# A four-layer Flamingo block on one core: the last feed-forward of layer 0 in free PSUM banks, the last head root on ScalarE, the key tables ahead of the attention

## The chip, the cores and the metric

The kernel runs on one core of one Trainium2 chip. The metric is the device time of one execution in microseconds, the median of several runs. A core has TensorE (PE; PEld are its weight loads), VectorE (DVE), ScalarE (ACT), GpSimd (POOL) and SyncE (SP, which here only issues DMAs). Each engine works through its own list of instructions in order; semaphores couple the lists.

## The reference, cut to what matters

The sizes are batch 4, sequence 256, width 256. Every step adds into a residual x.

```
x = x + tanh(g_xattn[0]) * mlstm(layernorm(x), ctx)      # 16 heads of 16; per head: hn = (h - mean) * rsqrt(var + 1e-6)
x = x + tanh(g_ffn[0])   * W2 gelu(q(W1 layernorm(x)))   # 1024 wide; q rounds to steps of 0.1 and clips
x = x + tanh(g_xattn[1]) * attention(layernorm(x), ctx)  # 16 heads of 128, 4 KV heads, 512 keys,
                                                         # RMS norm and rotary positions on queries and keys
x = x + tanh(g_ffn[1])   * experts(layernorm(x))         # 8 experts, one per token
```

Everything is float32. The rotation needs tables: cos and sin of every position, multiplied by the weights of the RMS norm. The key tables hold 16 tiles of positions and the query tables 8.

## The kernel before, in words

The program is a series of blocks, and a block begins on every engine when the one before it has ended on all: a first layer norm, the gate rows of the mLSTM, then `mlstm_and_ffn` (layer 0), `gqa_attention` (the attention of layer 1), and `experts`.

`mlstm_and_ffn` is a pipeline over the four batches, written out by hand: step k (0 to 5, `steps`, L401) does the heads of batch k, the normalisation of the heads and the first part of the feed-forward of batch k-1 ("ffn"), and the rest of batch k-2 ("rest"). The steps with nothing to overlap are the last two. At step k = 4 there are no heads left. Its lists are:

- ScalarE (L483): the Sin of all position angles (L486, 128x2048), the squares of the centred heads (L500), the copy of the turned layer norm `lnTb` (L508), the copy of the turned layer norm for the attention, `lnT2` (L514), and the four GELUs (L520).
- GpSimd (L440): variance + eps (`hve`, L450), then the power -0.5 in two halves (`rsqrt_heads`, L429, with `rs_done`), the same for the layer norms (`rsqrt_ln`), and for each quarter the last step of the rounding (L468).
- VectorE (L666): sums and division of the heads, `variance` (L608), `add_heads` (L612: scale by the root and the weights, add into X), `ln_stats` and `ln_normalise` of batch 3 (n = 0, for the feed-forward), `add_ffn` (L659) of batch 2, `ln_stats` and `ln_normalise` of batch 2 (n = 1, for the attention), then `clip` and `quantise` of the four quarters of the up projection.
- TensorE (L818): `down` of batch 2 (L806: 16 accumulating products, all into the bank `fps[:, 0]`), `turn(3, 0)` into the same bank, hence behind `x_done[1]`, `turn(2, 1)` into `fps[:, 1]`, `up(3, n)` for the four quarters (L791) into the two banks of `fps` in turn. At k = 5 there follow `down(3)`, which waits for all four GELUs (L810), and `turn(3, 1)`.

The PSUM banks of the heads (`sps`, two banks, and `eps_`, two) stand idle after the last heads.

The weights w1 and w2 of the feed-forward come in an earlier block; w2 lies in `last[:, 0:2048]`, where the attention later puts the cosines of the keys (`kcos`). The sines (`ksin`) lie where the angles (`ang`, `turns`) were. wq and wo are loaded at the start of `mlstm_and_ffn` by `loads_beside_heads` (L2099), on SP's queue, ahead of the stores of the projected context `ctx_kv`; these stores are done long before the block ends.

`gqa_attention` begins with a first part for batch 0: five tiles r = 0 to 4 (four of keys, one of queries). For each tile: ScalarE copies the projection to `raw` and squares it (L1155; the first two tiles come from `ctx_kv` by DMA), VectorE sums the squares and rotates (`rope_first` L1264, `rope_second` L1282), GpSimd makes the inverse norm and scales the keys by it (`inverse_norm` L1110), TensorE turns the tile (L1446). Before that, VectorE makes four key tables (L1346, helpers `rope_cos` and `rope_sin`, L941 and L948), GpSimd three of the four query tables (L1133), and VectorE the fourth behind tile 0 (L1352). TensorE projects through three banks in turn and is at most two or three tiles ahead. SP loads `raw` and `vin` (rows of V) and then, in `load_early` (L2125), the router, the ids, the fill of `sorted_x` (16.4 MB) and the gate weights. The scores of the first two heads follow (L1480), then 32 units a batch; unit i = 8 begins the products with wo (L1517).

## Time and profile before

| | us |
|---|---|
| median of three runs | 806.04 |
| lowest and highest run | 801.3, 806.13 |
| the profiled execution | 802.99 |
| its span, first to last instruction | 801.3 |
| TensorE busy in it | 710.6 |
| mean granted TensorE clock | 0.947 |

All rows come from the profiled execution. Times in them are microseconds from the start of its span, and L12 is line 12 of the kernel before. In a timeline a row shows start, duration, engine, line, operation, the tile written and the tiles read, the shape and the count of merged instructions; brackets give the idle time of the engine before it and what ended that. In windows, the granted clock is a share of 2.4 GHz.

### The profile page before, as it was taken

The page shows a single profiled execution, that of the slowest core. Times are in us where ns is not written, and L with a number is a line of the kernel's source. Part 1 is how long each engine was busy: PE and PEld are TensorE (multiplying, and loading weights), DVE is VectorE, ACT ScalarE, POOL GpSimd, SP SyncE. Part 2 cuts the span into 40 slices and gives each one's busy share as a digit, 9 for nine tenths or more (in the row PEclk, how much of TensorE's full clock was granted, in tenths as well). Part 3 has the DMA queues.
Part 4 walks back from the last instruction along what each step waited for, and adds up shares of the span by engine and source line. Part 5 has one row for each costly group of instructions (what it writes and reads, how often), then busy time and mean ns, then how long its engine had stood idle before and what let it go on. Part 6 is the DMA issues. An engine that isn't in the chain of part 4 may idle for free. (4 is left out here: it accounts for less than half of the span.)

```text
span 801.3 us, 11006 instructions
## 1 busy us (share of the span) xinstructions
PE 710.6 (89%) x3696; PEld 530.3 (66%) x3696; DVE 539.7 (67%) x1256; ACT 367.5 (46%) x742; POOL 296.6 (37%) x434
## 2 busy tenths in 40 slices
PE   3899999998555699999999998999989999679996
PEld 2356777777432478877688785778766888546664
DVE  5535576764548698987988987989879887423332
ACT  1422332323113566665656775666657666211110
POOL 1011534353237343461544543445715443201111
PEclk9799999899786899999999999999999999889999
DMA  6931100000029991100001100001030045060000
GB/s 206 366 133 40 40 1 2 1 0 1 0 66 326 315 335 62 53 2 1 0 15 35 33 2 0 1 27 54 1 106 0 15 160 169 21 211 10 16 15 9
DMA packets 25974, 57.11 MB, mean 71 GB/s; under 512 B 3600, under 2 KB 13202, under 8 KB 25248
## 3 DMA queue, kind: packets, MB, share of 16 engines
q1 hardware_dynamic: 23840, 52.94, 19.8%
q0 software_dynamic: 1360, 3.21, 1.1%
q8 instruction: 30, 0.49, 0.3%
q10 hardware_dynamic: 720, 0.27, 0.2%
q14 instruction: 24, 0.20, 0.1%
HBM read 49.01 MB, written 25.07 MB: 92 GB/s over the span
## 5 line engine op out<-in xcount | busy, mean ns | idle before, releaser
L1141 POOL TENSOR_SCALAR c_probs<-c_probs,c_inv 128x512 f32<-128x512 f32 x128 | 89.1, 696 | 217.7 <-DVE c_inv L1311 217.0
L1197 ACT ACTIVATE c_probs<-c_sps,c_bias,c_scale 128x512 f32<-128x512 f32 x128 | 99.6, 778 | 106.2 <-DVE c_bias L1306 104.8
L1299 DVE TENSOR_REDUCE c_nmax<-c_sps 128x1 f32<-128x512 f32 x128 | 87.6, 684 | 39.9 <-PE c_sps L1480 39.1
L1316 DVE TENSOR_TENSOR c_PTl<-c_tps,c_PTh 128x512 fp32r<-128x512 f32 x128 | 87.4, 683 | 7.1 <-ACT c_PTh L1202 7.1
L1504 PE MATMUL c_ops<-c_PTh,c_Vh 128*128 128x256 f32 x256 | 86.8, 339 | 4.7 <-ACT c_attnT L1209 2.5
L1429 PE MATMUL c_pps<-later,last 128*128 128x512 f32 x152 | 75.0, 618 | 2.3 <-DVE e_where L1694 2.3
L1202 ACT ACTIVATE c_PTh<-c_tps 128x512 fp32r<-128x512 f32 x128 | 75.6, 591 | 2.9 <-PE c_tps L1489 2.6
L1489 PE MATMUL c_tps<-const,c_probs 128*128 128x128 f32 x512 | 76.8, 272 | 0.0
L1517 PE MATMUL c_wps<-wo,c_attnT 128*128 128x256 f32 x256 | 75.4, 380 | 0.0
L1480 PE MATMUL c_sps<-c_KTh,c_qTh 128*128 128x512 f32 x128 | 69.1, 540 | 6.1 <-DVE c_qTl L1323 3.4
L1504 PE MATMUL c_ops<-c_PTh,c_Vl 128*128 128x256 f32 x256 | 72.3, 282 | 0.0
L1504 PE MATMUL c_ops<-c_PTl,c_Vh 128*128 128x256 f32 x256 | 72.0, 281 | 0.0
L1504 PEld LDWEIGHTS c_ops<-c_PTh,c_Vh 128*128 128x128 f32 x256 | 48.3, 189 | 27.9 <-DVE c_PTl L1316 13.4
L1489 PEld LDWEIGHTS c_tps<-const,c_probs 128*128 128x128 f32 x512 | 59.7, 140 | 3.7 <-issue 2.1
L1504 PEld LDWEIGHTS c_ops<-c_PTl,c_Vh 128*128 128x128 f32 x256 | 48.3, 189 | 8.6 <-issue 6.0
L1115 POOL TENSOR_TENSOR c_rn<-c_ve,const 128x4 f32<-128x4 f32 x48 | 50.6, 1053 | 4.0
L1480 PE MATMUL c_sps<-c_KTh,c_qTl 128*128 128x512 f32 x128 | 51.2, 400 | 0.0
L1480 PE MATMUL c_sps<-c_KTl,c_qTh 128*128 128x512 f32 x128 | 50.7, 396 | 0.0
L1504 PEld LDWEIGHTS c_ops<-c_PTh,c_Vl 128*128 128x128 f32 x256 | 48.3, 189 | 0.0
L1429 PEld LDWEIGHTS c_pps<-later,last 128*128 128x128 f32 x152 | 29.7, 198 | 25.9 <-issue 22.8
L1949 POOL DMA_INDIRECT out<-g_ys,g_xs x15 | 14.8, 986 | 83.3 <-DVE g_ys L1925 83.3
L562 DVE TENSOR_TENSOR b_C<-b_sps,b_E 128x1024 f32<-128x1024 f32 x16 | 19.5, 1216 | 32.8 <-POOL b_E L436 32.8
(250 smaller groups left out, 1516.1 us busy)
## 6 DMA issues: line engine op xcount, KB each, us to landing
sorted_x<-in_empty SPq DMA_DIRECT2D x1, 16416.0 KB, 56.7
ctx_kv<-last SPq DMA_DIRECT2D x16, 256.0 KB, 2.0
shared<-in_gate SPq DMA_DIRECT2D x8, 512.0 KB, 49.6
later<-in_up SPq DMA_DIRECT2D x8, 512.0 KB, 4.3
last<-in_down SPq DMA_DIRECT2D x8, 512.0 KB, 8.3
g_xs<-sorted_x SPq DMA_DIRECT2D x15, 256.5 KB, 3.6
later<-in_wqT SPq DMA_DIRECT2D x1, 2048.0 KB, 8.5
wo<-in_woT SPq DMA_DIRECT2D x1, 2048.0 KB, 14.0
```

Source lines behind the costliest of these rows:

```text
L562: dve.tensor_tensor(C[:, u % 2, :, :].rearrange("p (a h) s -> p a (h s)", a=2), sps[:, :, :], E[:, u % 2, :, :].rearrange("p (a h) s -> p ...
L1115: pool.tensor_tensor(rn[:, r, :], ve[:, r, :], const[:, C_NEGHALF:C_NEGHALF + REP], ALU.pow).then_inc(rn_done, 1)
L1141: pool.tensor_scalar(probs[:, i % 3, :], probs[:, i % 3, :], inv[:, i:i + 1], 1.0, ALU.mult, ALU.mult).then_inc(normed, 1)
L1197: act.activation(probs[:, i % 3, :], sps[:, i % 2, :], ACT.Exp, bias=bias[:, i:i + 1], scale=scale[:, i:i + 1], accum_out=total[:, i:i + 1 ...
L1202: act.activation(PTh[:, i // 2 % 2, :, i % 2, :], tps[:, i % 2, :].rearrange("p (k s) -> p k s", k=KT_TILES), ACT.Copy).then_inc(pt_high, 1)
L1299: dve.tensor_reduce(nmax[:, i:i + 1], sps[:, i % 2, :], AX.X, ALU.max, negate=True).then_inc(max_done, 1)
L1316: dve.tensor_tensor(PTl[:, i // 2 % 2, :, i % 2, :], tps[:, i % 2, :].rearrange("p (k s) -> p k s", k=KT_TILES), high, ALU.subtract).then_ ...
L1429: last = pe.matmul(proj_bank(r, early), lnT[:, c, tok:tok + P], w, start=(c == 0), stop=(c == DC - 1))
L1480: last = pe.matmul(sps[:, i % 2, :], q[:, n, i % REP, :], k[:, kv, :], start=(j == 0), stop=(j == 2))
L1489: last = pe.transpose(tps[:, i % 2, k * P:(k + 1) * P], probs[:, i % 3, k * P:(k + 1) * P], ident)
L1504: last = pe.matmul(ops[:, 0, 0:2 * P], v[:, k, kv * HD:(kv + 1) * HD], pt[:, pair % 2, k, :, :].rearrange("p h s -> p (h s)"), start=(k == ...
L1517: last = pe.matmul(wps[:, 0, 0:D], attnT[:, h % 4, :], wo[:, h, :], start=(h == 0), stop=(h == HEADS - 1))
```

## The change

It has three parts and what they need.

1. The root of the heads of the last batch (k = 4). ScalarE takes Sqrt of `hve`; VectorE makes key table 0 meanwhile, then takes the reciprocal and one Newton step (`refine`), and only then scales the heads. For the first three batches GpSimd does it as before.
2. The last feed-forward. `turn(3, 0)` writes into `sps[:, 0]` and `turn(2, 1)` into `sps[:, 1]`; `up(3, 0)` comes ahead of `turn(2, 1)`; and `last_down` adds quarter by quarter, each behind its own GELU, into the two banks of `eps_`.
3. The tables. Key tables 1 to 3 are made by VectorE after the last rounding, in this block. w2 moves into the first half of wo's tile, so `kcos` is free; wo is loaded after the block, first in `load_early`, and TensorE waits for it ahead of its first product. The first two tiles of `raw` are loaded in this block too. In the attention VectorE makes all four query tables, behind tile 0.

```diff
+        def turn_bank(b, n):
+            return sps[:, n, :] if b + 1 + n == B else fps[:, n, :]
+        def sum_bank(b, tt):
+            return eps_[:, tt, 0:D] if b == B - 1 else fps[:, 0, tt * D:(tt + 1) * D]
...
                         pool.tensor_scalar(hve[:, :], vsum[:, :], 1.0 / M_DH, EPS, ALU.mult,
                                            ALU.add).then_inc(hve_done, 1)
-                        rsqrt_heads(k - 1, 0)
+                        if heads:
+                            rsqrt_heads(k - 1, 0)
                     if heads:
                         mask(k, 1)
-                    if ffn:
-                        rsqrt_heads(k - 1, 1)
+                        if ffn:
+                            rsqrt_heads(k - 1, 1)
...
                     if k == B:
                         act.wait_ge(*arg_ready)
-                        act.activation(sc[:, :, :, :], sc[:, :, :, :], ACT.Sin)
+                        act.activation(sc[:, :, :, :], sc[:, :, :, :], ACT.Sin).then_inc(arg_ready[0], 1)
...
                         act.activation(sq[:, :, :], hc[:, :, :], ACT.Square).then_inc(squared, 1)
+                        if k == B:
+                            act.wait_ge(hve_done, k)
+                            act.activation(rs[:, :], hve[:, :], ACT.Sqrt).then_inc(rs_done, 1)
...
-                        act.activation(lnTb[:, :, :], fps[:, 0, :].rearrange("p (c s) -> p c s", c=DC),
+                        act.activation(lnTb[:, :, :], turn_bank(k - 1, 0).rearrange("p (c s) -> p c s", c=DC),
...
-                                       fps[:, 1, :].rearrange("p (c s) -> p c s", c=DC),
+                                       turn_bank(k - 2, 1).rearrange("p (c s) -> p c s", c=DC),
...
+                def refine():
+                    dve.wait_ge(rs_done, TPB * B - TPB + 1)
+                    dve.reciprocal(rs[:, :], rs[:, :]).then_inc(rs_done, 1)
+                    dve.wait_ge(rs_done, TPB * B - TPB + 2)
+                    dve.scalar_tensor_tensor(out=vsum[:, :], in0=rs[:, :], scalar=-0.5, in1=rs[:, :], op0=ALU.mult,
+                                             op1=ALU.mult).then_inc(rs_done, 1)
+                    dve.wait_ge(rs_done, TPB * B - TPB + 3)
+                    dve.tensor_tensor(vsum[:, :], vsum[:, :], hve[:, :], ALU.mult).then_inc(rs_done, 1)
+                    dve.wait_ge(rs_done, TPB * B - TPB + 4)
+                    dve.scalar_tensor_tensor(out=rs[:, :], in0=vsum[:, :], scalar=1.5, in1=rs[:, :], op0=ALU.add,
+                                             op1=ALU.mult).then_inc(rs_done, 1)
                 def add_heads(b):
-                    dve.wait_ge(rs_done, TPB * b + TPB)
+                    if b == B - 1:
+                        dve.wait_ge(arg_ready[0], arg_ready[1] + 1)
+                        key_table(dve, 0)
+                        refine()
+                    dve.wait_ge(rs_done, TPB * b + (TPB if b < B - 1 else 5))
...
                         for n in range(4):
                             clip(k - 1, n)
                             quantise(k - 1, n)
+                    if k == B:
+                        for n in range(1, 4):
+                            key_table(dve, n)
...
+                def last_down():
+                    for n in range(4):
+                        pe.wait_ge(gelu_done, 4 * B - 3 + n)
+                        for tt in range(TPB):
+                            for fc in range(n * QTR, n * QTR + QTR):
+                                last = pe.matmul(sum_bank(B - 1, tt), a[:, fc, tt * P:(tt + 1) * P], w2[:, fc, :],
+                                                 start=(fc == 0), stop=(fc == FC - 1))
+                    last.then_inc(down_done, 1)
                 def body(k, heads, ffn, rest):
+                    if k == B:
+                        down(k - 2, 0, 16)
+                        turn(k - 1, 0)
+                        pe.wait_ge(x_done[1], TPB * k - TPB)
+                        up(k - 1, 0)
+                        turn(k - 2, 1)
+                        for n in range(1, 4):
+                            up(k - 1, n)
+                        last_down()
+                        return
+                    if k == B + 1:
+                        turn(k - 2, 1)
+                        return
```

In the attention, and around it:

```diff
-                early.all_out(sp)
                 for b in range(B):
-                    for k in range(TPB):
-                        if b > 0:
+                    if b > 0:
+                        for k in range(TPB):
                             sp.wait_ge(roped, ROPES * b + k - 1)
-                        sp.dma_start(raw[:, k, :], early.ctx_kv[b * TPB + k]).then_inc(raw_in[k], 16)
+                            sp.dma_start(raw[:, k, :], early.ctx_kv[b * TPB + k]).then_inc(raw_in[k], 16)
...
-                rope_cos(pool, qcos, qw, sc, TILES, TILES, 0, q_tables_done)
-                rope_cos(pool, qcos, qw, sc, TILES, TILES, 1, q_tables_done)
-                rope_sin(pool, qsin, qw, sc, TILES, TILES, 1, q_tables_done)
...
-                for half in range(2):
-                    rope_cos(dve, kcos, kw, sc, 0, 2 * TILES, half, k_tables_done)
-                    rope_sin(dve, ksin, kw, sc, 0, 2 * TILES, half, k_tables_done)
                 dve.wait_ge(k_tables_done, 4)
                 for r in range(FIRST):
                     if r == 1:
-                        rope_sin(dve, qsin, qw, sc, TILES, TILES, 0, q_tables_done)
+                        for half in range(2):
+                            rope_cos(dve, qcos, qw, sc, TILES, TILES, half, q_tables_done)
+                            rope_sin(dve, qsin, qw, sc, TILES, TILES, half, q_tables_done)
...
+                    if b == 0 and n == 0:
+                        pe.wait_ge(*wo_ready)
                     last = pe.matmul(wps[:, 0, 0:D], attnT[:, h % 4, :], wo[:, h, :], start=(h == 0),
...
-        w2 = last[:, 0:2048].rearrange("p (c d) -> p c d", c=FC)
+        w2 = wo[:, 0:FC, :]
...
             def loads_beside_heads(sp):
                 sp.dma_start(wq[:, :, :], t["wqT"].rearrange("(c p) n -> p c n", p=P)).then_inc(attn_w_in, 16)
-                sp.dma_start(wo[:, :, :], t["woT"].rearrange("(h p) n -> p h n", p=P)).then_inc(attn_w_in, 16)
                 for n in range(AHEAD, 2 * TILES):
                     early.store(sp, n)
+                early.all_out(sp)
+                for k in range(TPB):
+                    sp.dma_start(raw[:, k, :], ctx_kv[k]).then_inc(raw_in[k], 16)
+            def key_table(dve, n):
+                if n == 0:
+                    dve.wait_ge(norm_w_in, 32)
+                half, sine = divmod(n, 2)
+                if sine:
+                    rope_sin(dve, ksin, kw, sc, 0, 2 * TILES, half, k_tables_done)
+                else:
+                    rope_cos(dve, kcos, kw, sc, 0, 2 * TILES, half, k_tables_done)
...
             def load_early(sp):
+                sp.dma_start(wo[:, :, :], t["woT"].rearrange("(h p) n -> p h n", p=P)).then_inc(w2_in, 16)
```

## Rows read from the trace of the kernel before

**Rows 1.** The page: busy time of each engine, its share, number of instructions.

```profile
PE 710.6 (89%) x3696; PEld 530.3 (66%) x3696; DVE 539.7 (67%) x1256; ACT 367.5 (46%) x742; POOL 296.6 (37%) x434
```

**Rows 2.** Timeline, heads of batch 3: start, duration, engine, line, operation, idle time before.

```profile
195.14 0.69 DVE L610 TENSOR_REDUCE b_vsum<-b_sq 128x32 f32<-128x512 f32 x1 [0.84 <-ACT b_sq L500]
...
195.91 0.22 POOL L450 TENSOR_SCALAR b_hve<-b_vsum 128x32 f32<-128x32 f32 x1 [5.21 <-DVE b_vsum L610]
...
196.21 5.76 POOL L431 TENSOR_TENSOR b_rs<-b_hve,const 128x16 f32<-128x16 f32 x2
...
202.00 0.69 DVE L614 TENSOR_TENSOR b_hn<-b_hc,b_rs 128x512 f32<-128x512 f32 x1 [6.18 <-POOL b_rs L431]
```

**Rows 3.** Timeline, the last layer norms and feed-forward.

```profile
207.09 0.87 DVE L662 SCALAR_TENSOR_TENSOR X<-f_fps,gains,X 128x256 f32<-128x256 f32 x2
...
208.01 1.12 PE L787 MATMUL f_fps<-const,f_ln 128*128 128x128 f32 x4 [9.36 <-DVE X L662]
...
210.25 0.74 DVE L639 TENSOR_SCALAR f_ln<-X,f_mv,f_rstd 128x256 f32<-128x256 f32 x2 [1.10 <-POOL f_rstd L426]
...
211.94 8.04 PE L801 MATMUL f_fps<-f_lnTb,shared 128*128 128x256 f32 x32
...
214.84 0.69 DVE L647 TENSOR_SCALAR f_q<-f_fps 128x512 f32<-128x512 f32 x1 [3.86 <-PE f_fps L801]
...
220.03 0.69 DVE L647 TENSOR_SCALAR f_q<-f_fps 128x512 f32<-128x512 f32 x1 [0.58 <-PE f_fps L801]
...
222.69 7.14 PE L813 MATMUL f_fps<-last 128*128 128x256 f32 x32 [2.70 <-ACT last L520]
...
229.87 0.88 DVE L662 SCALAR_TENSOR_TENSOR X<-f_fps,gains,X 128x256 f32<-128x256 f32 x2 [8.69 <-PE f_fps L813]
```

**Rows 4.** Timeline, the start of the attention up to its first scores.

```profile
235.43 2.33 DVE L944 TENSOR_TENSOR last<-later,kw 128x1024 f32<-128x1024 f32 x1 [1.66 <-PEq L415]
...
235.43 3.75 PE L1429 MATMUL c_sps<-later,last 128*128 128x512 f32 x4 [0.95 <-PEq L415]
...
242.09 1.21 DVE L957 TENSOR_TENSOR last<-later,kw 128x1024 f32<-128x1024 f32 x1
...
243.33 0.69 DVE L1268 TENSOR_REDUCE c_ss<-c_probs 128x4 f32<-128x512 f32 x1
...
245.93 0.68 DVE L954 SCALAR_TENSOR_TENSOR last<-later,qw 128x512 f32<-128x512 f32 x1
...
250.60 2.83 POOL L1121 TENSOR_SCALAR c_y<-c_y,c_rn 128x128 f32<-128x128 f32 x4
...
265.52 0.77 PE L1480 MATMUL c_sps<-c_KTh,c_qTh 128*128 128x512 f32 x1 [2.75 <-DVE c_KTl L1328]
```

**Rows 5.** Windows: length, busy (count) of PE, PEld, DVE, ACT, POOL; clock, DMA share, GB/s.

```profile
203.00:204.00 1.00, 0.00 (x0) 0.00 (x0) 0.97 (x2) 0.00 (x0) 0.00 (x0) 0.83 0.00 0
246.19:263.30 17.11, 12.52 (x36) 6.33 (x36) 13.36 (x24) 8.33 (x15) 16.04 (x25) 0.75 1.04 322
254.00:255.00 1.00, 1.00 (x4) 0.73 (x3) 0.28 (x1) 0.97 (x3) 0.90 (x2) 0.57 0.70 219
```

**Rows 6.** Timeline, small operations and a table load.

```profile
6.29 0.20 ACT L2052 ACTIVATE gains<-gains 128x4 f32<-128x4 f32 x1 [1.40 <-DMA scale_row<-in_ln_scale]
...
191.08 0.21 DVE L587 SCALAR_TENSOR_TENSOR b_den<-b_num 128x32 f32<-128x32 f32 x1
...
191.77 0.35 DVE L596 RECIPROCAL b_rden<-b_den 128x32 f32<-128x32 f32 x1
...
212.19 0.60 ACT L514 ACTIVATE last<-f_fps 128x512 f32<-128x512 f32 x1 [2.43 <-PE f_fps L787]
...
212.80 1.28 ACT L520 ACT_TABLE_LOAD   x1
```

**Rows 7.** The page, DMA issues: queue, count, KB each, us to landing.

```profile
wo<-in_woT SPq DMA_DIRECT2D x1, 2048.0 KB, 14.0
```

**Rows 8.** Waits of ScalarE from 40 to 95 us: for whom, us, times, longest.

```profile
ACT last L890 <- PE f_fps L882: 24.5, 11, 4.7
```

**Rows 9.** Timeline, the first product with wo.

```profile
292.41 0.60 PE L1517 MATMUL c_wps<-wo,c_attnT 128*128 128x256 f32 x2
```

More of the change, by code:

```diff
@@ L784, in turn @@
                         pe.wait_ge(early.staged, 2 * TILES)
+                    bank = turn_bank(b, n)
                     for tt in range(TPB):
                         for c in range(DC):
-                            last = pe.transpose(fps[:, n, c * S_LEN + tt * P:c * S_LEN + (tt + 1) * P],
+                            last = pe.transpose(bank[:, c * S_LEN + tt * P:c * S_LEN + (tt + 1) * P],
                                                 ln[:, n, tt, c * P:(c + 1) * P], ident)
@@ L992, in gqa_attention @@
         vin = m.sb("c_vin", [P, TPB, KV_HEADS * HD])
-        raw = m.sb("c_raw", [P, 2, 512])
         sq = m.sb("c_sq", [P, 512])
@@ L1023, in gqa_attention @@
         wps = m.ps("c_wps", 1)
-        k_tables_done = m.sem("c_k_tables_done")
         q_tables_done = m.sem("c_q_tables_done")
-        raw_in = [m.sem(f"c_raw_in{k}") for k in range(2)]
-        v_in = m.sem("c_v_in")
         names = ("proj_done raw_done squared summed products roped ve_done rn_done scaled "
@@ L2001, in flamingo @@
         attn_w_in = mem.sem("attn_w_in")
+        raw = Memory(nc, aw).sb("c_raw", [P, 2, 512])
+        raw_in = [mem.sem(f"c_raw_in{k}") for k in range(2)]
+        v_in = mem.sem("c_v_in")
+        k_tables_done = mem.sem("c_k_tables_done")
         pos = Memory(nc, aw).sb("pos", [P, 2 * TILES], I32)
```

18 lines of the change are left out of this document (6 added, 12 removed).

## The prediction

> **What bounds the kernel now.** I read the page's busy line first [rows 1]: TensorE is busy for 710.6 of 801.3 us, and no other engine for more than 67%. So the attention and the experts, where it is nearly always busy, only get shorter if they start earlier; what a change can win lies where TensorE waits. The timeline of the stretch between the last heads and the first attention scores is full of such waits, and it is a single chain. It begins on VectorE and GpSimd [rows 2]: the sum of squares of the last heads ends at 195.83 (195.14 + 0.69), GpSimd makes variance + eps (0.22) and then takes 5.76 us for two powers, and VectorE, idle for 6.18 us, can scale the heads only at 202.00. Then come the last two layer norms [rows 3]: TensorE, idle for 9.36 us (since 198.65), turns the fourth batch at 208.01, held by the add into X that ends at 207.96; it turns the third batch once its layer norm is there, at 210.99, and only then begins the up projections, at 211.94. VectorE clips the four quarters at 214.84 to 220.03, 1.73 apart, and the down projection starts 2.7 us after the last quarter has been summed, at 222.69, since it waits for all four GELUs. Its sum is used at 229.87, and 5.56 us later the attention begins, at 235.43 [rows 4]. There the key tables hold VectorE until 243.3, so that the first sum of squares is late, and everything behind it on GpSimd: the stretch from 246.19 to 263.30 shows GpSimd busy for 16.04 of 17.11 us in 25 instructions [rows 5], and the first scores follow at 265.52.
>
> **Part 1, the root on ScalarE.** GpSimd still makes variance + eps, done at 196.13. VectorE meanwhile makes key table 0: 1.21 us for 128x1024, from the one such operation with GpSimd quiet [rows 4], hence 195.87 to 197.08. ScalarE loads a table (1.28) and takes the root of 128x32, for which the nearest small activation gives 0.20 [rows 6]. The load of the GELU table at 212.80 starts where the copy before it ends, while the first quarter is clipped only at 214.84, so I let the new load start at 195.12, when Square ends (the sum of its result starts at 195.14): table in at 196.40, root at 196.6, in the shadow of the key table. The Newton step is one reciprocal (0.35) and three small operations (0.21 each) [rows 6], with 0.04 between them: 1.14 us, to 198.22. The heads are scaled 3.8 us earlier than at 202.00. Bounds: if GpSimd's operation had to wait for the whole key table, or if the load began only with its data, the root would be there at 197.6, and the gain 3.3; I take 3.8, because both would need a row that I don't see. Nothing bounds it further up, as VectorE is busy throughout.
>
> The row of the table load (1.28) is where the Trainium skill can be weighed: "ScalarE: Activation LUTs", section "Table sets: the hidden batching unit", advises against mixing functions of different sets and puts a switch at about 2.7 us, while its section on what a load costs has 1283 ns. By 2.7 the root would come at 198.0 and the gain fall to 2.9; the rows of this kernel side with the shorter figure.
>
> **Part 2, the last feed-forward in free banks.** From here the layer norm of batch 3 ends at 203.4. TensorE turns it at once, since the bank is one of the score banks and no longer waits for the add into X: 1.12 at half clock [rows 3], copy 0.60 [rows 6], up projection from 205.2. Before, less the 3.8 won, it would be 208.1: 2.9 won. The first quarter cost 2.90 (211.94 to 214.84), partly at half clock, and I leave it so: to 208.1. The third batch's layer norm ended at 210.99, now 207.2, so its turn doesn't wait, but it now stands between the first and the second quarter: 1.12, or half of that at full clock; I take 0.9 lost. ScalarE's copy and GELU load then end near 210.9, for a GELU whose input is ready at about 210.1; no later GELU feels that. The quarters follow each 1.73 us, the last summed at 214.2. Now the down projection is in quarters: each takes a quarter of 7.14, 1.8 us, longer than the 1.73 between GELUs. The first starts at once, its GELU long done; the last starts at 219.6, its GELU done by 216.9 (2.7 after the last sum, as before). So the gap of 2.7 goes and the 7.14 stay. Sum for this part: 2.9 - 0.9 + 2.7 = 4.7. With part 1 the down sum is ready 8.5 us earlier, at 221.3.
>
> The three other key tables start when the last rounding is issued, 215.4, and take 3 x 1.25 to 219.1: covered with 2.2 us to spare. If GpSimd's last rounding made one of them as slow as the contended 2.33 [rows 4], 1.1 more, still covered; were all three so, the add would be 1.1 us late. Unlike the table itself, that last rounding waits for nobody until 219.6.
>
> **Part 3, the start of the attention** (offsets from its first instruction). The raw rows are there already, loaded long before on a queue that stood idle; ScalarE's square (as long as its copies, 0.6) ends at +0.7, VectorE's sum (0.69) at +1.4, the rotation at +3.4 (sum and rotation took from 243.33 to 245.93 or a little more). The key tables' 7.87 us, 235.43 to 243.30, are gone. VectorE gets the query tables, four of 0.68 instead of one [rows 4]: +3.4 to +6.1; GpSimd loses three of them, whose end nobody awaited. The sum for the second tile comes at +6.8, its rotation, in another 2.1, at +8.9. GpSimd scales the first tile at +3.5 to +6.1, waits 0.7 for that sum, and scales the second at +9.0. In the trace it did so at 250.60, which is +15.17. So 6.2 us won; from there GpSimd's chain is unbroken as it was. Upper bound 7.2, the whole delay of the first sum (+7.9 before, +0.7 now); lower bound under the rivals. SP's other work: two loads of V rows stand first, then wo, 14.0 us from issue to landing [rows 7], then the fill and the gates, which end some 6 us later relative to the start (2 MB at the stretch's 322 GB/s [rows 5]); the routing of later batches and the experts need them, not this stage.
>
> The query tables now run beside GpSimd's scaling of the first tile, and the key table of 2.33 beside GpSimd against 1.21 alone [rows 4] shows what that can cost; the one query table made beside such a scaling took 0.68, so the forecast has no term for it, and the other case is a rival below.
>
> **Cost nothing.** The other changes of banks, the guard around the root of the heads (the same calls in the same order for the first three batches), w2 in wo's place, wo's load out of the heads stage. wo's 2 MB went beside the context projections, whose copies on ScalarE waited 24.5 us for TensorE [rows 8] and never for a transfer, so nothing is won there.
>
> **Sum.** 3.8 + 4.7 + 6.2 = 14.7. The profiled execution, 802.99 with a span of 801.3, becomes 788.3 (span 786.6). It lies 3 us under the median of the runs: 806.04 - 14.7 = 791.3. About 1%, 8.1 us, is what a measurement of this kernel tells from none.
>
> **Rivals.** *TensorE at half clock bounds the start of the attention* (0.12). The granted clock was half from the first projection, and came back between 254 and 255 [rows 5]; during 203 to 204 it fell, 5 us after TensorE's last matmul. If it now stays at 1.2 GHz over the whole start, the projections of the last tile and of the two V tiles take 3.75 each instead of about 1.9, and three turns 0.5 more: 7 us, all that part 3 wins. With half of that lost the gain is 11, with all of it 8.5; I price the rival at 10, 796. For it speaks that the old chain had TensorE at half clock up to +19; against it that GpSimd, not TensorE, was without a gap. *VectorE and GpSimd slow each other* (0.08): with GpSimd's scaling of the first tile, 2.6, stretched by the ratio of 2.33 to 1.21 to 5.0, part 3 brings 3.8 and the time is 793.7. The "GPSIMD Engine Reference", section "Specifications", of the Trainium skill speaks for it: the two engines share their SBUF interfaces, and collide when a VectorE instruction has two SBUF inputs, as the tables have. The 2.33 agrees, the 0.68 does not. *The clock stays low through the feed-forward* (0.07): all four up quarters at half clock, 3.4 each (twice the 1.73), are 13.8 against 8.1, 5.7 more: 797. Against: the work is dense from 205 on, and in the trace the clock was back within the first quarter, since 2.90 is less than 3.4. *wo is late* (0.03), the one that ends slower. The first product with wo stood at 292.41 [rows 9] and will now stand at about 277.7. Wo is now issued at about 228, ahead of 16.4 MB of fill and 4 MB of gates on the same queue. Were its packets to be served evenly with those, 22.9 MB at the 322 GB/s of the attention's start land at about 299: 21 us of waiting in TensorE's order, 791.3 + 21 = 812. It decides from a landing later than 292.4; a landing in order, 242, leaves 35 us. *It doesn't do what it says*: the root stays exposed behind the table load; that is the 0.5 above, inside the range.
>
> **Numbers.** Forecast 0.70, rivals 0.12, 0.08, 0.07, 0.03, in their order. The range: below, the lowest run, 801.3, less 14.7, and 1 us for part 3's upper bound: 785.5; above, over the rivals that lose time in a clock or a port: 798. Of the first rival a third, and of the one with the slow feed-forward half, end within 1%, about 0.08; wo late ends slower, 0.03; the rest, 0.89, is faster by more.
>
> **What would show it.** Right: the heads scaled about 2.4 us after the sum of squares; an activation Sqrt that waits for no table; the first down quarter right behind the last up quarter; TensorE's first attention instruction near 226.9; the first scores near 250.8, 23.9 after it instead of 30.1; no wait on wo. Wrong: a wait of VectorE on ScalarE's root of over 0.5 us, a half clock beyond 209, a GpSimd scaling of 4 us beside the query tables, first scores more than 26 us after the start, or a wait of TensorE for the transfer of wo.

## The result, and the profile after

The kernel after takes 791.09 us (median of four runs, 789.02 to 793.2) beside 803.81 for the kernel before in the same four rounds: ratio 0.9857, interval 0.9823 to 0.989, so by the ratio 11.5 us less (8.8 to 14.2), by the two medians 12.7. Five more rounds, told below, gave 791.54 beside 801.61 and a ratio of 0.988 (0.9838 to 0.9921), so 9.6 us less (6.3 to 13.0). That 791.09 is nearly the forecast 791.3 is partly luck: the forecast starts from 806.04, which is 2.2 above the kernel before in these rounds, and takes off 14.7, which is 2.0 more than the medians differ by and more than either interval allows. The profiled execution took 793.2, its span 791.5.

The page, busy time of each engine [rows 1]:

```profile
PE 714.7 (90%) x3696; PEld 532.4 (67%) x3696; DVE 539.3 (68%) x1263; ACT 368.6 (47%) x744; POOL 287.6 (36%) x429
```

The work is the same, only spread over less time. In the timelines below the columns are those of [rows 2]; the line numbers are now those of the kernel after. First the last heads, the counterpart of [rows 2] and of the small operations of [rows 6]:

```profile
194.61 0.21 DVE L599 SCALAR_TENSOR_TENSOR b_den<-b_num 128x32 f32<-128x32 f32 x1
...
198.65 1.28 ACT L512 ACT_TABLE_LOAD   x1
...
198.66 0.69 DVE L622 TENSOR_REDUCE b_vsum<-b_sq 128x32 f32<-128x512 f32 x1 [0.84 <-ACT b_sq L509]
...
199.26 1.22 DVE L999 TENSOR_TENSOR last<-later,kw 128x1024 f32<-128x1024 f32 x1
...
199.43 1.13 POOL L458 TENSOR_SCALAR b_hve<-b_vsum 128x32 f32<-128x32 f32 x1 [5.21 <-DVE b_vsum L622]
...
200.59 0.23 ACT L512 ACTIVATE b_rs<-b_hve 128x32 f32<-128x32 f32 x1 [0.66 <-POOL b_hve L458]
...
200.85 0.35 DVE L626 RECIPROCAL b_rs<-b_rs 128x32 f32<-128x32 f32 x1 [0.37 <-ACT b_rs L512]
...
201.92 0.69 DVE L642 TENSOR_TENSOR b_hn<-b_hc,b_rs 128x512 f32<-128x512 f32 x1
```

The table load starts with the end of Square and waits for nothing. The root (L512) has to wait for GpSimd, though, whose small operation took 1.13 us instead of 0.22: it starts 0.17 after key table 0 (L999) and ends at 200.56, 0.08 after it. VectorE then waits 0.37 us for the root. The heads are scaled 3.26 us after the start of the sum of squares; before it was 6.86 [rows 2].

The last feed-forward, the counterpart of [rows 3]:

```profile
207.13 0.66 PE L819 MATMUL b_sps<-const,f_ln 128*128 128x128 f32 x4 [3.33 <-DVE f_ln L667]
...
208.57 3.65 PE L833 MATMUL f_fps<-f_lnTb,shared 128*128 128x256 f32 x8 [0.78 <-ACT f_lnTb L520]
...
212.05 0.60 PE L819 MATMUL b_sps<-const,f_ln 128*128 128x128 f32 x4
...
212.26 0.69 DVE L675 TENSOR_SCALAR f_q<-f_fps 128x512 f32<-128x512 f32 x1 [1.37 <-PE f_fps L833]
...
214.42 0.69 DVE L675 TENSOR_SCALAR f_q<-f_fps 128x512 f32<-128x512 f32 x1 [1.01 <-PE f_fps L833]
...
217.67 7.07 PE L856 MATMUL b_eps<-wo,last 128*128 128x256 f32 x32
...
217.88 0.69 DVE L675 TENSOR_SCALAR f_q<-f_fps 128x512 f32<-128x512 f32 x1 [0.57 <-PE f_fps L833]
...
218.94 1.22 DVE L1009 SCALAR_TENSOR_TENSOR last<-later,kw 128x1024 f32<-128x1024 f32 x1
...
219.11 1.52 POOL L477 TENSOR_SCALAR f_r<-f_r 128x512 f32<-128x512 f32 x1 [1.11 <-DVE f_r L684]
...
220.08 1.63 DVE L999 TENSOR_TENSOR last<-later,kw 128x1024 f32<-128x1024 f32 x1
...
221.63 1.21 DVE L1012 TENSOR_TENSOR last<-later,kw 128x1024 f32<-128x1024 f32 x1
...
224.78 0.88 DVE L690 SCALAR_TENSOR_TENSOR X<-b_eps,gains,X 128x256 f32<-128x256 f32 x2 [1.94 <-PE b_eps L856]
```

The turn (L819) comes 0.8 us after the start of the layer norm's last step and takes 0.66 at full clock; the clock then fell between 208.5 and 209 (0.58 in that window, 0.50 from 209 to 212), and the first up quarter (L833, eight instructions) takes 3.65 us, nearly all at half clock. The down projection (L856) starts before the last clip (217.88) and runs 7.07 us without a gap. The last of GpSimd's roundings (219.11) takes 1.52 instead of 0.62 beside a key table (L1009), and holds up the down projection nowhere; the next key table (L999), which starts while it runs, takes 1.63 instead of 1.21. The tables end at 222.84, 1.94 before the sum is used.

The start of the attention, the counterpart of [rows 4, 7, 8]; the last row is the first product with wo, of [rows 9]:

```profile
230.52 3.75 PE L1467 MATMUL c_sps<-later,last 128*128 128x512 f32 x4 [0.94 <-PEq L423]
...
231.23 0.69 DVE L1309 TENSOR_REDUCE c_ss<-c_probs 128x4 f32<-128x512 f32 x1 [2.56 <-ACT c_probs L1209]
...
231.32 0.43 SPq L2181 DMA_DIRECT2D wo<-in_woT  x1
...
233.83 0.69 DVE L999 TENSOR_TENSOR last<-later,qw 128x512 f32<-128x512 f32 x1
...
234.10 3.67 POOL L1168 TENSOR_SCALAR c_y<-c_y,c_rn 128x128 f32<-128x128 f32 x4 [0.38 <-DVE c_y L1336]
...
236.34 0.67 DVE L1309 TENSOR_REDUCE c_ss<-c_probs 128x4 f32<-128x512 f32 x1
...
239.34 3.25 POOL L1168 TENSOR_SCALAR c_y<-c_y,c_rn 128x128 f32<-128x128 f32 x4
...
255.00 0.77 PE L1518 MATMUL c_sps<-c_KTh,c_qTh 128*128 128x512 f32 x1 [2.75 <-DVE c_KTl L1369]
...
281.39 0.60 PE L1557 MATMUL c_wps<-wo,c_attnT 128*128 128x256 f32 x2
```

The first sum is ready 1.4 us after the first projection, as forecast. GpSimd's scaling of the first tile takes 3.67 us, beside four query tables that take 0.68 to 0.78. The first scores stand 24.48 us behind the first projection (30.09 before), and wo, landed 11.5 us after its issue, has been there for 38 us when it is needed.

**The upstream code.** The whole comparison of the two profiles doesn't add up from these stages alone. The span fell by 9.8 us, while the stretch from the division of the last heads (b_den) to the first scores fell from 74.44 (191.08 to 265.52) to 60.39 (194.61 to 255.00), 14.05. The division itself comes 3.53 us later, behind instructions that the change leaves alone (of what runs ahead of it, only some transfers moved). A further 0.69 us is lost between the scores and the end. So every experiment below is read from that division on; its start is given in a column of its own.

### The profile page after: what moved, and what is told of

Same layout as the page of the kernel before. It is cut to its first block and busy times, and to the rows that moved or that the text cites. A ratio compares the mean times of both kernels' runs of the same rounds, so it can differ in the third digit from the quotient of the medians.

```text
span 791.5 us, 11010 instructions
## 1 busy us (share of the span) xinstructions
PE 714.7 (90%) x3696; PEld 532.4 (67%) x3696; DVE 539.3 (68%) x1263; ACT 368.6 (47%) x744; POOL 287.6 (36%) x429
## 3 DMA queue, kind: packets, MB, share of 16 engines
q0 software_dynamic: 1360, 3.21, 1.1%
```

## The experiments

before_again is the kernel before, after_again the kernel after, both unchanged; every other one is the kernel after with the edit shown. The experiments are read in the stretch from the division to the scores, and each rests on one profile. The times of the whole can't carry them: the ratios have intervals 0.4 to 1.3% wide, and those of all experiments but three overlap with both intervals of the kernel after (0.9823 to 0.989 and 0.9838 to 0.9921). wo_behind_the_fill lies clear of both, ffn_as_before only just (from 0.9922), and best lies clear of the second alone (up to 0.9834). A ratio is always to the kernel before in the same rounds.

All intervals are us from the start of that division (b_den of the last batch), read from each profile. "Heads" is the scaling of the heads, "last clip" the clip of the fourth quarter, "sum" the first use of the down sum, "attention" its first projection, "scores" the first scores; the last column is the attention's start up to the scores.

| kernel | division at | heads | last clip | sum | attention | scores | last two apart |
|---|---|---|---|---|---|---|---|
| before | 191.08 | 10.92 | 28.95 | 38.79 | 44.35 | 74.44 | 30.09 |
| before_again | 189.05 | 10.92 | 29.10 | 38.94 | 44.49 | 74.64 | 30.15 |
| after | 194.61 | 7.31 | 23.27 | 30.17 | 35.91 | 60.39 | 24.48 |
| after_again | 192.90 | 7.31 | 23.22 | 30.13 | 35.92 | 60.41 | 24.49 |
| root_on_gpsimd | 189.56 | 10.92 | 28.46 | 35.37 | 41.38 | 65.86 | 24.48 |
| ffn_as_before | 188.48 | 7.30 | 25.59 | 38.03 | 44.03 | 68.52 | 24.49 |
| down_waits_for_all | 188.56 | 7.32 | 24.88 | 38.26 | 44.28 | 68.48 | 24.20 |
| tables_as_before | 192.46 | 6.66 | 23.91 | 30.82 | 36.83 | 67.22 | 30.39 |
| table0_to_the_end | 188.53 | 6.66 | 22.43 | 29.34 | 35.26 | 59.75 | 24.49 |
| query_tables_early | 189.59 | 7.31 | 24.96 | 31.87 | 37.88 | 61.48 | 23.60 |
| warm_tensor_engine | 189.97 | 7.31 | 24.50 | 31.41 | 36.95 | 61.46 | 24.51 |
| wo_behind_the_fill | 188.95 | 7.30 | 24.43 | 31.34 | 36.89 | 61.38 | 24.49 |
| best | 191.61 | 6.65 | 21.55 | 28.46 | 34.01 | 57.42 | 23.41 |

**before_again and after_again**: both kernels unchanged.

> The kernel before, unchanged, for a second profile. In the first pair of profiles the kernel after stood 3.5 us behind at the first division of the last heads (194.61 against 191.08), in code that the change doesn't touch. Theory (TensorE's granted clock falls at other moments from one execution to the next): this second execution differs from the first by 1 to 5 us ahead of that division, and from it on to the first scores of the attention by less than 1 (74.4 us). Rival (the change itself costs 3.5 us upstream): this one stands at 191 +- 0.5 again.

> The changed kernel, unchanged, for a second profile and a closer ratio. Theory: from the first division of the last heads to the first scores 60.4 +- 1 us as in its first profile, while the division itself comes anywhere from 191 to 195; the ratio to before is 0.982 to 0.986. Rival (3.5 us are lost upstream by the change): the division at 194.6 again.

The division came at 189.05 and at 192.90, and over the eleven profiles with the changed code ahead of it anywhere between 188.48 and 194.61, 190.5 in the mean, beside 190.1 for the two profiles of the kernel before. So the 3.5 us of the first pair are no cost of the change. The stretch from the division to the scores repeats to 0.2 us in each of the two pairs. That closeness is partly chance: wo_behind_the_fill, whose code is the same up to the attention, has its last clip 1.2 later.

The theory puts the differences down to TensorE's granted clock. Ahead of the division this isn't shown: the mean granted clock of the first 185 us was 0.94 in before_again and 0.90 in after_again, which goes with the later division, but 0.91 in both profiles of the first pair, whose divisions lie 3.5 apart. That the clock differs for one and the same code is shown right behind the division, at the down projection of the third batch (windows with columns as in [rows 5], for PE alone: length, busy, clock, DMA share, GB/s; first before_again, then after_again):

```profile
189.10:197.10 8.00, 7.14 (x32) 1.00 0.00 0
```

```profile
192.90:200.90 8.00, 7.58 (x28) 0.79 0.00 0
```

Full clock in one execution, 0.79 in the other. The single execution of before_again took 801.21. after_again has a median of 791.54 beside 801.61 for the kernel before, ratio 0.988 (0.9838 to 0.9921), a little above the 0.982 to 0.986 that I had expected.

**root_on_gpsimd**: part 1 undone.

```diff
-                        if k == B:
-                            act.wait_ge(hve_done, k)
-                            act.activation(rs[:, :], hve[:, :], ACT.Sqrt).then_inc(rs_done, 1)
...
-                        key_table(dve, 0)
-                        refine()
...
+                        for n in range(4):
+                            key_table(dve, n)
```

> Part 1 undone: GpSimd makes the root of the last heads by two powers again, no Sqrt, no Newton step, and key table 0 joins the other three behind the last rounding. Theory: from the division to the scaled heads 10.9 us instead of 7.3, and all that follows 3.6 later; four tables behind the rounding take 5 us and still end before the sum of the down projection, so the first scores are 3.6 us later (64.0 after the division). Rival (the end is set by something else, such as the up projection at half clock): under 2 us later.

The heads are scaled 3.61 us later, as the theory says, but the scores 5.45 (65.86 against 60.41); the time is 793.0, ratio 0.9899 (0.9867 to 0.9932). The turn behind the longer pause, and the second quarter, now run at half clock too:

```profile
194.38 0.22 POOL L458 TENSOR_SCALAR b_hve<-b_vsum 128x32 f32<-128x32 f32 x1 [5.21 <-DVE b_vsum L618]
...
194.69 5.76 POOL L439 TENSOR_TENSOR b_rs<-b_hve,const 128x16 f32<-128x16 f32 x2
...
205.70 1.12 PE L812 MATMUL b_sps<-const,f_ln 128*128 128x128 f32 x4 [8.57 <-DVE f_ln L659]
...
207.59 3.75 PE L826 MATMUL f_fps<-f_lnTb,shared 128*128 128x256 f32 x8 [0.78 <-ACT f_lnTb L516]
...
211.13 1.06 PE L812 MATMUL b_sps<-const,f_ln 128*128 128x128 f32 x4
```

With nothing beside it, variance + eps takes 0.22 here. The turns take 1.12 and 1.06 instead of 0.66 and 0.60, and from the first clip to the second it is 3.19 us (2.16 in the kernel after). Of the 1.8 us beyond the theory, about 1 can't be put down to the later root: with the root on ScalarE the second quarter was slow too in some executions, that of wo_behind_the_fill for one, and against it the scores here are 4.5 later.

**ffn_as_before**: part 2 undone, banks, order and down projection.

```diff
-            return sps[:, n, :] if b + 1 + n == B else fps[:, n, :]
+            return fps[:, n, :]
...
-            return eps_[:, tt, 0:D] if b == B - 1 else fps[:, 0, tt * D:(tt + 1) * D]
+            return fps[:, 0, tt * D:(tt + 1) * D]
...
-                    if k == B:
-                        down(k - 2, 0, 16)
...
-                        turn(k - 2, 1)
-                        return
```

> Part 2 undone: the turns and the down sum in the two banks of the feed-forward, both turns ahead of the up projection, and the down projection behind all four GELUs. Theory: the down sum is used 35.2 us after the division instead of 30.2, 5.0 later, and the first scores too (65.4). Rival (part 2 only moved a wait, and the down projection was bound elsewhere): under 2.5 us later.

The scores come 8.1 us later, not 5.0 (797.89, ratio 0.9947, 0.9922 to 0.9971). The last clip is 2.4 later, in which the banks and the order of the turns stand together; no run takes them apart. The rest lies at the down projection:

```profile
214.07 0.69 DVE L675 TENSOR_SCALAR f_q<-f_fps 128x512 f32<-128x512 f32 x1 [0.57 <-PE f_fps L833]
...
215.14 1.22 DVE L996 SCALAR_TENSOR_TENSOR last<-later,kw 128x1024 f32<-128x1024 f32 x1
...
215.31 1.52 POOL L477 TENSOR_SCALAR f_r<-f_r 128x512 f32<-128x512 f32 x1 [1.11 <-DVE f_r L684]
...
217.64 8.83 PE L845 MATMUL f_fps<-wo,last 128*128 128x256 f32 x32 [3.61 <-ACT last L532]
...
226.51 0.88 DVE L690 SCALAR_TENSOR_TENSOR X<-f_fps,gains,X 128x256 f32<-128x256 f32 x2 [7.47 <-PE f_fps L845]
```

It starts 3.57 us after the last clip (2.66 before, [rows 3]), because the last rounding now takes 1.52 beside a key table and is on the path here; and it takes 8.83 instead of 7.14: TensorE's granted clock was full in the pause and fell between 218.2 and 218.6, 0.6 to 1.0 us into the projection (0.50 in the window from 219 to 221). In the kernel before the same projection kept full clock behind a pause of 2.70.

**down_waits_for_all**: only the waiting for all four GELUs comes back.

```diff
+                        pe.wait_ge(gelu_done, 4 * B)
                         last_down()
```

> One half of part 2 undone: free banks and the new order stay, but the last down projection waits for all four GELUs. Theory: it starts 3.6 us after the last clip (rounding beside a key table 1.5, GELU) instead of 0.2 before it; the sum comes 3.6 later, and 1.7 more if the pause costs TensorE its clock as it did with part 2 undone: 64 to 66 us to the first scores. Rival: 2.7 later, as the forecast's term has it.

```profile
216.92 9.87 PE L856 MATMUL b_eps<-wo,last 128*128 128x256 f32 x32 [3.52 <-ACT last L532]
```

The pause is 3.52 us and the projection takes 9.87 instead of 7.07; the granted clock was 0.50 from 216 to 221. From the last clip to the sum it is 13.38 us (24.88 to 38.26) instead of 6.91: in this execution of the changed kernel the wait costs 6.5, of which 3.7 are the start and 2.8 the clock. (Its scores are 8.1 late, but 1.7 of that arose ahead of the last clip, in a slower second quarter.) 794.62, ratio 0.9886 (0.9823 to 0.995). Against the kernel before, splitting the wait brought less, 2.9: there the projection started 2.66 after the last clip, and ran at full clock. The 6.5 are what the wait would cost beside the key tables, and with the clock as it fell here.

**tables_as_before**: the tables back at the start of the attention.

```diff
-                        dve.wait_ge(arg_ready[0], arg_ready[1] + 1)
-                        key_table(dve, 0)
                         refine()
...
-                        for n in range(1, 4):
-                            key_table(dve, n)
...
+                rope_cos(pool, qcos, qw, sc, TILES, TILES, 0, q_tables_done)
+                rope_cos(pool, qcos, qw, sc, TILES, TILES, 1, q_tables_done)
+                rope_sin(pool, qsin, qw, sc, TILES, TILES, 1, q_tables_done)
...
+                for half in range(2):
+                    rope_cos(dve, kcos, kw, sc, 0, 2 * TILES, half, k_tables_done)
+                    rope_sin(dve, ksin, kw, sc, 0, 2 * TILES, half, k_tables_done)
```

> Part 3 undone in its core: VectorE makes the four key tables and GpSimd three query tables at the start of the attention again; raw rows stay loaded early and wo late. Theory: from the attention's first projection to the first scores 30.1 us instead of 24.5. With no key table beside it GpSimd's variance + eps takes 0.22 instead of 1.13, the root is bound by the table load, and the heads are scaled 6.7 us after the division, 0.6 earlier; in all the first scores come at 65.4 instead of 60.4. Rival (the early raw rows alone give a good part of it): under 28 us from the projection to the scores.

The start of the attention takes 30.39 us, so the raw rows loaded early bring nothing there without the tables, and the heads come at 6.66, as expected. The scores come at 67.22, 1.8 later than the theory: the second quarter was slow again. 796.41, ratio 0.9898 (0.9833 to 0.9963).

**table0_to_the_end**: the first key table out of the root's shadow.

```diff
-                        dve.wait_ge(arg_ready[0], arg_ready[1] + 1)
-                        key_table(dve, 0)
                         refine()
...
-                        for n in range(1, 4):
+                        dve.wait_ge(arg_ready[0], arg_ready[1] + 1)
+                        for n in range(4):
                             key_table(dve, n)
```

> Key table 0 leaves the shadow of the root and joins the other three behind the last rounding. Theory (it holds up GpSimd's variance + eps, 1.13 us instead of 0.22, and then the Newton step): variance + eps 0.22, the root bound by the end of the table load, heads scaled 6.65 us after the division instead of 7.31; four tables take 5 us and end before the down sum, so the scores come 0.65 earlier. Rival (the 1.13 has another cause, or the fourth table is now late): no gain, or later.

```profile
192.57 1.28 ACT L512 ACT_TABLE_LOAD   x1
...
193.36 0.22 POOL L458 TENSOR_SCALAR b_hve<-b_vsum 128x32 f32<-128x32 f32 x1 [5.21 <-DVE b_vsum L622]
...
193.86 0.23 ACT L512 ACTIVATE b_rs<-b_hve 128x32 f32<-128x32 f32 x1
...
194.13 0.35 DVE L626 RECIPROCAL b_rs<-b_rs 128x32 f32<-128x32 f32 x1 [0.86 <-ACT b_rs L512]
...
195.19 0.69 DVE L640 TENSOR_TENSOR b_hn<-b_hc,b_rs 128x512 f32<-128x512 f32 x1
```

As the theory says: 0.22, the root right at the end of the table load, the heads at 6.66, the scores at 59.75, 0.66 earlier. 789.16, ratio 0.9821 (0.9777 to 0.9865). In this stretch the table in the shadow of the root cost more than leaving the shadow empty; on the whole time the gain isn't told from noise.

**query_tables_early**: two query tables behind the last layer norm.

```diff
+                    if k == B + 1:
+                        for n in range(2):
+                            query_table(dve, n)
...
-                        for half in range(2):
+                        for half in range(1, 2):
                             rope_cos(dve, qcos, qw, sc, TILES, TILES, half, q_tables_done)
```

> Two of the four query tables are made by VectorE behind the last layer norm, where it idles 1.85 us up to the attention; two stay behind tile 0. Theory (in the attention's start the query tables slow GpSimd's scaling of the first tile, 3.67 us against 2.62, and make it wait for the second sum): first scaling about 3.0, second at +7.8 instead of +8.8, first scores at +23.4 instead of +24.5. Rival (GpSimd is slowed by all of VectorE's work and the tables are only part of it): under 0.4 us earlier.

```profile
231.05 3.15 POOL L1170 TENSOR_SCALAR c_y<-c_y,c_rn 128x128 f32<-128x128 f32 x4 [0.38 <-DVE c_y L1338]
...
236.02 2.79 POOL L1170 TENSOR_SCALAR c_y<-c_y,c_rn 128x128 f32<-128x128 f32 x4
```

The start of the attention is 0.89 shorter (23.60), between theory and rival. The first scaling takes 3.15 instead of 3.67 and the second 2.79 instead of 3.25, but it still starts at +8.55: the query tables are a part of what slows GpSimd. That VectorE's rotation of the next tile is the rest is argued, not tested. Since a slow second quarter came in this execution, the scores stand at 61.48; 790.66, ratio 0.9827 (0.9783 to 0.9871).

**warm_tensor_engine**: seven idle products in TensorE's pause. They compute nothing that is read.

```diff
                         down(k - 2, 0, 16)
+                        for n in range(7):
+                            pe.matmul(eps_[:, 1, 0:D], w1[:, 0, 0:P], w1[:, 1, 0:D], start=True, stop=True)
                         turn(k - 1, 0)
```

> The changed kernel with seven products of w1 with itself behind the third batch's down projection, into the bank of the later sum and read by nobody (each about 0.45 us, 3.1 in all): TensorE works through most of its pause before the last layer norms. Theory (that pause is why the granted clock is half in the first up quarter and sometimes in the second): the turn and the first two quarters run at full clock; from the division to the second clip about 17.9 us instead of 19.8 (21.5 in other executions), and the first scores at 58.5 instead of 60.4 to 62.4. Rival (the clock falls whatever TensorE does there): no gain.

```profile
200.00:202.00 2.00, 0.56 (x3) 1.00 0.00 0
202.00:204.00 2.00, 1.01 (x4) 0.66 0.00 0
204.00:206.00 2.00, 1.71 (x4) 0.50 0.00 0
```

The clock fell all the same. The pause that was left, 200.57 to 202.50, was at full clock (1.00 in every window up to 202.50); the fall came right behind it, in the turn (0.66 from 202.50 to 203), and the first quarter took 3.75. 790.88, ratio 0.9826 (0.9794 to 0.9858), scores at 61.46. The theory that this pause is the cause fails as I had it.

The traces show more on when the second quarter is slow. Five profiles share the code up to the last clip. In after and after_again the third batch's down projection itself had run partly at half clock (8.77 and 8.72 us instead of 7.14), the pause behind it was 3.3 us, the turn was at full clock (0.66), and the last clip came at 23.2 to 23.3. In query_tables_early, wo_behind_the_fill and down_waits_for_all the projection took 7.14, the pause 4.95, the turn 1.11, and the last clip came at 24.4 to 25.0. The length of the pause alone doesn't decide, though: table0_to_the_end and tables_as_before both have a pause of 4.30 and a turn of 0.66, and the second quarter was slow only in the latter (3.37 from the first clip to the second against 2.17).

**wo_behind_the_fill**: the late wo made real.

```diff
             def load_early(sp):
-                sp.dma_start(wo[:, :, :], t["woT"].rearrange("(h p) n -> p h n", p=P)).then_inc(w2_in, 16)
...
                              t["empty"].unsqueeze(0).to_broadcast([SLOTS // P, P, ROW])).then_inc(filled, 16)
+                sp.dma_start(wo[:, :, :], t["woT"].rearrange("(h p) n -> p h n", p=P)).then_inc(w2_in, 16)
```

> The changed kernel with wo's load issued behind the 16.4 MB fill of sorted_x on the same queue instead of ahead of it. The rival of the forecast that wo comes late, made real. Theory (a queue serves in order): wo lands some 60 us after its issue, about 55 to 60 us behind the attention's start, and the first product with wo, due 51 us behind it, waits 5 to 12 us; the whole is as much slower. Rival (transfers of one queue share the engines): wo lands in under 45 us, and nothing changes.

wo was issued at 228.40 and landed after 59.5 us, and TensorE's first product with it waited (view of waits, 270 to 310 us; us in total, times, longest):

```profile
PE c_wps L1557 <- DMA wo<-in_woT: 10.7, 1, 10.7
```

800.85, ratio 0.9962 (0.9941 to 0.9983), by the ratios 6.6 to 8.4 us slower than the kernel after. The transfers ahead of wo were served first: ahead of the fill wo lands in 11.5 us, behind it in 59.5 (the fill itself took 54.0). The place of that one line decides whether the change brings about 10 to 12 us or 3.

**best**: table 0 to the end, two query tables early, and six idle products in the pause, the edits as above.

> The changed kernel with key table 0 behind the last rounding, two query tables behind the last layer norm, and six idle products of TensorE in its pause. Theory, by adding what each showed: 0.65 + 0.9 + 1.9 to 3.6 earlier at the first scores, 55.5 to 57 us after the division instead of 60.4; ratio to before 0.977 to 0.983. Rival (they overlap, the tables now end too late for the down sum): over 58 us.

788.88, ratio 0.98 (0.9765 to 0.9834); the scores at 57.42, a little later than the 55.5 to 57 of the sum of the parts, and 3.0 earlier than after. The first quarter took 1.97 us, at full clock:

```profile
202.00:204.00 2.00, 0.53 (x4) 1.00 0.00 0
204.00:206.00 2.00, 1.22 (x7) 1.00 0.00 0
206.00:208.00 2.00, 1.59 (x11) 1.00 0.00 0
```

It has the shortest stretch up to the scores and the lowest median of all, but its interval overlaps that of table0_to_the_end, whose profiled execution took the same time (786.43 against 786.47), and the first interval of the kernel after; that it beats the kernel after rests on that stretch, in one profile, rather than on the times of the whole.

## Why the prediction was right, point by point

- **Part 1, the root** (3.8 forecast). 3.61 measured (10.92 to 7.31), the same in two executions. The shadow of the key table held, but my lower case, that GpSimd's operation is held up by it, came true: 1.13 us instead of 0.22, of which 0.37 reached VectorE. I had discounted it for want of a row; table0_to_the_end shows that it is the key table, and that without it the gain is 4.26. A row was there. In the kernel before, GpSimd's 128x4 variance (L1113) starts at 244.10, beside a rotation step of VectorE with two inputs (L1277, 243.93 to 244.61), takes 0.57 us and ends 0.06 after it, as the 1.13 ended 0.08 after the key table; at 253.51, with nothing beside it, it takes 0.19. The table load took 1.28 again. The 2.7 that the Trainium skill gives in "ScalarE: Activation LUTs", "Table sets: the hidden batching unit", is for a whole switch; its section on the cost counts a drain of about 1.38 beside the load. No such drain shows here: in table0_to_the_end the root starts at 193.86, right at the end of the load that began at 192.57 behind Square, and by 2.7 that kernel would have been 1.4 slower.
- **Part 2, the feed-forward** (4.7 forecast). 5.0 in the first pair of profiles (38.79 - 30.17 less 3.61). The terms came otherwise than I had them: the first quarter took 3.69 up to its clip instead of 2.90, the turn at full clock 0.66 instead of 1.12, and the down projection started 0.2 before the last clip instead of 2.66 after it. In three of the five profiled executions with this code (query_tables_early, wo_behind_the_fill and down_waits_for_all, all the same up to there) the second quarter was slow as well, and the last clip came 1.2 to 1.7 later (24.43 to 24.96 against 23.2). Undoing part 2 costs 8.1 rather than 4.7: with the key tables where they now are, the old order would also pay for the slowed rounding and for the clock.
- **Part 3, the attention's start** (6.2 forecast). 5.61 measured (30.09 to 24.48). The sum at +1.4, the rotation at +3.4 and the second sum at +6.5 came about as worked out; GpSimd's scalings took 3.67, 3.25, 3.21 and 2.36 instead of 2.6, 2.8, 2.3 and 2.4. The first of these, beside the query tables, cost nothing against the forecast: the second scaling starts at +8.82 (forecast +9.0), a gain of 6.35. The step that was off is the next one, that GpSimd's chain goes on from there as it was: the third starts at +13.54 (+19.47 before, a gain of 5.93) and the fourth at +18.22 (+23.84, 5.62). The rival of the two engines slowing each other held in kind, at a quarter of its price. Here VectorE was hardly slowed (one query table of four took 0.78); in the last feed-forward one key table took 1.63 instead of 1.21. The rule of the Trainium skill that I had put beside it ("GPSIMD Engine Reference", "Specifications": contention when a VectorE instruction has two SBUF inputs) agrees with the rows here, the 1.13, the 1.52 and the 3.67; my counter-row, one query table of 0.68, looked at the wrong engine.
- **The sum** (14.7 forecast). To the first scores it was 14.05 in the first pair of profiles and 14.23 in the second; 0.69 and 0.59 of that are lost again up to the end. The whole fell by less, 11.5 and 9.6 us by the ratios, and 14.7 lies above both intervals; the range held, but the gain was put too high and the starting time too high as well. As far as the traces tell, the term that was too small is the cost of TensorE's clock, which I had put in once, at its old value. The second quarter costs 1.2 to 1.7 more in some executions. The start of the experts costs 1.3 more in the first profile of the kernel after and 1.2 in the second (from the last product with wo to the first expert output 27.4 and 27.2 us instead of 26.1 and 26.0), of which 0.6 came back within the attention. There the first gate projection took 3.62 us at a granted clock of 0.50 in both; before it took 2.82 and 2.88. No run tests why the clock is lower there. As an estimate from these numbers, 14.7 less 0.65 for the parts, less 0.9 for the second quarter (three of five), less 0.7, gives about 12.4, inside both intervals (8.8 to 14.2 and 6.3 to 13.0). (The range's lower end, 801.3 - 14.7 - 1, is 785.6 and not 785.5.)
- **TensorE at half clock at the attention's start**: it stayed half from the first projection to about 242, 12 us (19 before), and the scores still came 24.5 behind it. In root_on_gpsimd the clock was full from 234 to 237 within that stretch (1.00 in each window of 1 us), and it took 24.48 all the same, so nothing was lost there. **The slow feed-forward** came in part, as said. **wo late** didn't come, and the experiment shows what held it off.
- What I had named as signs: Sqrt waited for no table, but for GpSimd; the first down quarter was right behind the last up quarter; 24.5 us to the scores instead of 23.9; half clock lasted to 212 rather than 209 in that execution, which is the sign that came out wrong and the size that was off. The attention's start at 230.52 and the scores at 255.00 missed the forecast 226.9 and 250.8, for most part by the 3.5 us ahead of the division.

## What to carry to other kernels

Work put into the shadow of a wait is free only for the engine that does it: here a key table of VectorE held up the very GpSimd operation whose result was awaited, and the better place was an empty stretch at the end. A wait ahead of a dense piece of TensorE work can cost twice, by its length and by the half clock that comes with it: the wait for all four GELUs cost its 2.7 us in the kernel before, whose projection kept full clock, and 6.5 when it was put back into the kernel after. And when two profiles differ by more than the changed stage explains, compare from a fixed instruction ahead of it: the code ahead moved by up to 6 us, the stage by 0.2 in both pairs, and by up to 1.7 once more profiles of the same code were there. A forecast of the time itself carries the error of its starting point, too: the median of three runs stood 2 us above the kernel before in the rounds of the result.

## What the runs showed of the hardware that I had not expected

- When VectorE's instruction reads two tensors from SBUF and GpSimd works beside it, the one that starts second hardly gets on until the other has ended. GpSimd second: 0.22 became 1.13 us, ending 0.08 after the key table, 0.62 became 1.52, and 0.19 became 0.57, ending 0.06 after. VectorE second: the key table at 220.08 took 1.63 instead of 1.21; GpSimd's rounding ended 0.55 after its start. In the kernel before, three key tables beside GpSimd's query tables took 2.33, 2.28 and 2.28 instead of 1.21. Where VectorE's instructions are long and GpSimd's short, nearly all of the cost is GpSimd's. That the order decides is read from these rows; no run changes the order alone.
- TensorE's granted clock falls and rises at moments that differ between executions: the same eight instructions of the first up quarter took 3.65 us in the kernel after, 3.75 with seven idle products in the pause ahead of them, and 1.97 with six and an earlier root. The turn ahead of them, in code that is the same, took 0.66 in both profiles of the kernel after and 1.11 in wo_behind_the_fill. What decides it stays open.
- SP's queue served wo's 2 MB in the order of issue: it landed in 11.5 us ahead of a fill of 16.4 MB, and in 59.5 behind it.
